# Paired exponentials and an earlier projection in the last attention steps, and 16 instead of 32 shared rows per expert

## The diff under test

- In the last 40 steps one exponential covers two PSUM banks (two steps), and its semaphore rises by two.
- The turn of the second half's first 128 channels goes from step 237 to 221, its copy from step 239 on ScalarE to step 222 on VectorE, the two projections from steps 243 and 247 to 226 and 230.
- The copy of unit 6's output (step 227) goes from ScalarE to VectorE.
- UR is 16, not 32: WIDE is 144, not 160, and CAP 272, not 288. In the M tiles each expert's 16 rows still begin at a multiple of 32 (QUAD), and the rows between them are masked. A list is LIST = 1152 rows apart, not 1024.

```diff
-UR = 32
-PER = P // UR
+UR = 16
+QUAD = 32
+PER = P // QUAD
+LIST = T + P
 CAP = 2 * P + UR
...
-NSLOT = (E * T) + P
+NSLOT = E * LIST + P
...
-            3 * STEPS + 13: (1, "combT", 0), 3 * STEPS + 15: (1, "copy", 0),
-            3 * STEPS + 19: (1, "wo", 0), 3 * STEPS + 23: (1, "wo", 1)}.items()}
+            3 * STEPS - 3: (1, "combT", 0), 3 * STEPS + 2: (1, "wo", 0), 3 * STEPS + 6: (1, "wo", 1)}.items()}
...
-                        row = (PER * e + j) * T + 2 * P
-                        sp.dma_start(xg[UR * j:UR * j + UR, x % 2], xg_d[row:row + UR, :]).then_inc(xg_in[x % 2], 16)
+                        row = (PER * e + j) * LIST + 2 * P
+                        sp.dma_start(xg[QUAD * j:QUAD * j + UR, x % 2], xg_d[row:row + UR, :]).then_inc(xg_in[x % 2], 16)
...
-                if t % 4 == 0 and t >= 8:
-                    act.wait_ge(av_ps, 16 * i + t // 4 - 1)
-                act.wait_ge(sct_ps, n + 1)
-                nc.scalar.activation(prob[:, t % 8], psum[:, score_bank(n, t)], ACT.Exp,
-                                     scale=HD ** -0.5).then_inc(exp_ready, 1)
+                if isinstance(n, int) and n >= TAIL:
+                    if t % 4 == 1:
+                        act.wait_ge(av_ps, 16 * i + t // 4 - 1)
+                    if t % 2:
+                        act.wait_ge(sct_ps, n + 1)
+                        c, bk = (t - 1) % 8, score_bank(n - 1, t - 1)
+                        nc.scalar.activation(prob[:, c:c + 2], psum[:, bk:bk + 2], ACT.Exp,
+                                             scale=HD ** -0.5).then_inc(exp_ready, 2)
+                else:
+                    ...
-                if r == (3 if isinstance(n, int) and n >= TAIL else 1) and t > 3:
+                if r == 1 and t > 3 and not (isinstance(n, int) and n >= TAIL):
                     osb_copy(u - 1, (t // STEPS - 1) % 2)
...
+                if isinstance(n, int) and n == TAIL + 6:
+                    dve.wait_ge(combT_ps, 3)
+                    V.tensor_copy(combT[:, 0], psum[:, bank(1, 0)]).then_inc(combT_ready, 1)
+                if isinstance(n, int) and n == LAST + 3:
+                    dve.wait_ge(av_ps, 8 * (UNITS - 1))
+                    V.tensor_copy(osb[:, (UNITS - 2) % 2], psum[:, 6]).then_inc(osb_ready, 1)
...
-                        o = slice(0, P) if len(es) == 1 else slice(UR * j, UR * j + UR)
+                        o = slice(0, P) if len(es) == 1 else slice(QUAD * j, QUAD * j + UR)
```

More of the change, by code:

```diff
@@ L69 @@
 C_LIST = C_TOK + TT
-NCONST = C_LIST + E
+C_SHARED = C_LIST + E
+NCONST = C_SHARED + 1
 def constants():
@@ L87, in constants @@
     c[:, C_TOK:C_TOK + TT] = np.arange(TT) * P + p[:, None]
-    c[:, C_LIST:C_LIST + E] = e * T
+    c[:, C_LIST:C_LIST + E] = e * LIST
+    c[:, C_SHARED] = p % QUAD < UR
     inv_freq = np.float32(1) / np.float32(10000) ** (np.arange(0, H, 2, dtype=np.float32) / np.float32(H))
@@ L577, in load_xg @@
                     for j in range(PER):
-                        row = (PER * e + j) * T + 2 * P
-                        sp.dma_start(xg[UR * j:UR * j + UR, x % 2], xg_d[row:row + UR, :]).then_inc(xg_in[x % 2], 16)
+                        row = (PER * e + j) * LIST + 2 * P
+                        sp.dma_start(xg[QUAD * j:QUAD * j + UR, x % 2], xg_d[row:row + UR, :]).then_inc(xg_in[x % 2], 16)
                 else:
-                    row = e * T + (P if kind == "B" else 0)
+                    row = e * LIST + (P if kind == "B" else 0)
                     sp.dma_start(xg[:, x % 2], xg_d[row:row + P, :]).then_inc(xg_in[x % 2], 16)
@@ L614, in _ @@
                     with sp.If_lt(sp.to_reg(i), more):
-                        row = sp.value_load(row_i[0:1, bass.ts(i, 1)], min_val=0, max_val=E * T)
+                        row = sp.value_load(row_i[0:1, bass.ts(i, 1)], min_val=0, max_val=E * LIST)
                         sp.dma_start(xg[:, 0], xg_d[bass.ds(row, P), :]).then_inc(more_in, 16)
@@ L767, in _ @@
                 for e in FILLS[u]:
-                    fill(e * T, (e + 1) * T)
+                    fill(e * LIST, (e + 1) * LIST)
                 if u == NQ - 1:
-                    fill(E * T, NSLOT)
+                    fill(E * LIST, NSLOT)
                 pool.wait_ge(av_ps, 8 * u + 8)
@@ L1003, in steps @@
                 u, r, n = place(i, t)
-                if t % 4 == 0 and t >= 8:
-                    act.wait_ge(av_ps, 16 * i + t // 4 - 1)
-                act.wait_ge(sct_ps, n + 1)
-                nc.scalar.activation(prob[:, t % 8], psum[:, score_bank(n, t)], ACT.Exp,
-                                     scale=HD ** -0.5).then_inc(exp_ready, 1)
+                if isinstance(n, int) and n >= TAIL:
[7 more added lines that the diff above has]
+                else:
+                    if t % 4 == 0 and t >= 8:
+                        act.wait_ge(av_ps, 16 * i + t // 4 - 1)
+                    act.wait_ge(sct_ps, n + 1)
+                    nc.scalar.activation(prob[:, t % 8], psum[:, score_bank(n, t)], ACT.Exp,
+                                         scale=HD ** -0.5).then_inc(exp_ready, 1)
                 if isinstance(n, int) and n < 4:
@@ L1391, in xgT_copy @@
                     dve.wait_ge(xgT_ready, ROWS_IN.index(TILES.index(("M", e // PER))) + 1)
-                    V.tensor_copy(xgT[:, par, :, P:], xgT_m[:, :, UR * j:UR * j + UR])
+                    V.tensor_copy(xgT[:, par, :, P:], xgT_m[:, :, QUAD * j:QUAD * j + UR])
                 turned_x(par).then_inc(xgT_ready, 1)
@@ L1423, in take_meta @@
                     pad = const[:, C_PAD:C_PAD + 1]
-                    link(V.tensor_tensor(off[:, K:], m[:, 1:2], pad, ALU.subtract))
+                    link(V.scalar_tensor_tensor(out=off[:, K:], in0=m[:, 1:2], scalar=pad, in1=const[:, C_SHARED:C_SHARED + 1],
+                                                op0=ALU.subtract, op1=ALU.mult))
                     for k in range(K):
@@ L1469, in _ @@
             link(V.tensor_reduce(tiles, cmp_j, AX.X, ALU.add))
-            V.tensor_scalar(delta, tiles, -1.0, float(T // P), ALU.mult, ALU.add)
+            V.tensor_scalar(delta, tiles, -1.0, float(LIST // P), ALU.mult, ALU.add)
             link(V.tensor_tensor(cmp, tiles.unsqueeze(1).to_broadcast([P, E, E]),
@@ L1484, in _ @@
             link(V.tensor_scalar(ex_n, ex_r, float(P), float(CAP), ALU.mult, ALU.add))
-            V.tensor_scalar(row_i, ex_n, float(E * T), None, ALU.min).then_inc(more_ready, 1)
+            V.tensor_scalar(row_i, ex_n, float(E * LIST), None, ALU.min).then_inc(more_ready, 1)
             take_meta(3)
```

## The program it belongs to

```python
x = x + attn(layernorm(x))          # RoPE; softmax attention, mixed by a gate with linear attention; then Wo
x = x + ffn(layernorm(x))

def ffn(x):
    top_v, top_i = top_k(x @ router_w.T, 2)      # 2 of 8 experts for each token
    w = softmax(top_v)
    for each expert e:
        h = silu(x @ gate_w[e].T) * (x @ up_w[e].T)
        out += w[:, e] * (h @ down_w[e].T)
```

## Where the time went without the edit

| what | value |
|---|---|
| median of three runs | 407.31 us (406.38 to 407.88) |
| the profiled execution's own time | 405.84 us |
| its span in the profile | 403.7 us |
| TensorE (PE) busy | 381.3 us, 94% |
| VectorE (DVE) busy | 245.1 us, 61% |
| ScalarE (ACT) busy | 209.5 us, 52% |
| chain that ended last, by engine | PE 62%, DVE 21%, issue 4%, ACT 4%, DMA 4% |
| granted TensorE clock, mean of the span | 0.993 |

### Its profile

One profiled execution on the slowest core, in us unless ns is written; L12 is line 12 of the kernel. 1 busy time (PEld: TensorE's weight loads), 2 busy tenths in 40 slices (PEclk: granted clock), 3 DMA queues, 4 the chain that ended last, 5 costly groups with the idle time before them and its releaser, 6 DMA issues.

```text
span 403.7 us, 9351 instructions
## 1 busy us (share of the span) xinstructions
PE 381.3 (94%) x3805; PEld 236.7 (59%) x3806; DVE 245.1 (61%) x496; ACT 209.5 (52%) x397; POOL 137.2 (34%) x137
## 2 busy tenths in 40 slices
PE   8999888999999999998989999999999999999992
PEld 3465552333333333433433334999899998997991
DVE  7887979889889898589799210776133241230310
ACT  4569656877868787466667988221111111212120
POOL 7339885130403115021137212017442212413321
PEclk9999999999999999999999999999999999999997
DMA  7326014573582919612024396602632121321342
GB/s 249 109 100 98 20 39 83 80 223 104 132 264 69 319 15 317 187 47 97 2 88 149 91 414 181 201 15 85 201 67 40 29 51 28 44 43 23 37 119 26
DMA packets 22824, 45.25 MB, mean 112 GB/s; under 512 B 4464, under 2 KB 15472, under 8 KB 21936
## 3 DMA queue, kind: packets, MB, share of 16 engines
q0 software_dynamic: 9280, 30.41, 27.0%
q1 hardware_dynamic: 13116, 14.00, 13.3%
q10 hardware_dynamic: 388, 0.27, 0.2%
HBM read 23.76 MB, written 15.59 MB: 97 GB/s over the span
## 4 chain that ended last, share of the span: by engine, by line
PE 62%; DVE 21%; issue 4%; ACT 4%; DMA 4%; POOL 2%; SPq 1%; ACTq 1%; DVEq 0%; POOLq 0%
PE psum L1515 59%; DVE mem L1197 13%; ACT mem L1007 3%; POOL xg_d L781 2%; DMA mem<-x 1%; DVE mem L1142 1%; DMA mem<-xg_d 1%; PE psum L1828 1%; DMA xg_d<-mem 1%; PE psum L1676 1%; DVE mem L1245 1%; PE psum L1702 1%; PE psum L1720 1%; ACTq L981 0%; DVE mem L1152 0%
## 5 line engine op out<-in xcount | busy, mean ns | idle before, releaser
L1515 PE MATMUL psum<-mem 98*32 98x512 bf16 (+12 forms) x3673 | 368.5, 392 | 12.8 <-DVE mem L1197 6.5
L1515 PEld LDWEIGHTS psum<-mem 98*32 98x32 bf16 (+7 forms) x3673 | 223.2, 126 | 146.1 <-ACT mem L1007 35.4
L1197 DVE TENSOR_REDUCE mem<-psum 128x1 f32<-128x1024 f32 x128 | 152.1, 1218 | 27.2 <-PE psum L1515 26.8
L1007 ACT ACTIVATE mem<-psum 128x512 f32<-128x512 f32 x256 | 138.5, 610 | 46.8 <-PE psum L1515 45.4
L1032 ACT ACTIVATE mem<-psum 128x384 f32<-128x384 f32 (+3 forms) x32 | 15.1, 471 | 72.5 <-PE psum L1515 72.5
L805 POOL DMA_INDIRECT sum_d<-mem x17 | 26.7, 1570 | 68.6 <-ACT mem L1040 48.0
L753 POOL DMA_DIRECT2D mem<-gate_up x21 | 15.4, 740 | 76.2 <-DMA mem<-mem 76.2
L1384 DVE COPY mem<-mem 128x3 f32<-128x3 f32 x18 | 3.3, 185 | 54.7 <-PE psum L1828 54.7
L1397 DVE TENSOR_TENSOR mem<-mem,psum 128x384 f32<-128x384 f32 (+3 forms) x32 | 16.8, 527 | 29.9 <-ACT mem L1035 27.9
L1040 ACT ACTIVATE mem<-psum,mem 128x256 f32<-128x256 f32 x18 | 8.5, 473 | 41.0 <-PE psum L1515 41.0
L781 POOL DMA_INDIRECT xg_d<-mem x16 | 15.9, 993 | 7.3 <-issue 4.5
(11 more groups left out here) (136 smaller groups left out, 197.1 us busy)
## 6 DMA issues: line engine op xcount, KB each, us to landing
xg_d<-mem POOLq DMA_DIRECT2D x8, 1036.0 KB, 12.1
mem<-gate_up POOLq DMA_DIRECT2D x8, 688.0 KB, 5.1
mem<-gate_up POOLq DMA_DIRECT2D x8, 624.0 KB, 6.9
mem<-down POOLq DMA_DIRECT2D x4, 1024.0 KB, 9.2
mem<-mem SPq DMA_DIRECT2D x54, 64.0 KB, 2.8
mem<-mem SPq DMA_DIRECT2D x18, 128.0 KB, 4.5
mem<-xg_d SPq DMA_DIRECT2D x16, 129.5 KB, 2.2
mem<-x SPq DMA_DIRECT2D x4, 256.0 KB, 4.3
```

Of the source, the lines that this page charges most:

```text
L1007: nc.scalar.activation(prob[:, t % 8], psum[:, score_bank(n, t)], ACT.Exp, scale=HD ** -0.5).then_inc(exp_ready, 1)
L1197: V.tensor_reduce(mx[:, par, k:k + 1], banks(2 * (k % 2), 2), AX.X, ALU.max).then_inc(max_ready, 1)
L1515: return nc.tensor.matmul(*a, **k)
```

## A guess before measuring

TensorE was taken to bound most of both touched stages. From 407.3 us, 2 us off for the last attention steps and 4.3 us for narrower expert matmuls gave 401.0 us, range 398.6 to 404.2.

## On the chip

The edit saved 1.4% of the run time.

The changed kernel takes 401.23 us, the median of four runs (400.35 to 402.51); the kernel before, over the same number, takes 407.14 us (406.38 to 407.88). The ratio is 0.9857, with a 95% interval of 0.9824 to 0.9890. The profiled execution has a span of 398.2 us where the one of before had 403.7.

What follows compares the result with a forecast made beforehand.

Steps and rivals of the forecast that it cites:

- 4.3 us in the expert stage: Expert stage B tiles: 352 matmuls narrowed from 160 to 144 columns, 4.7 us by price, of which 4.3 us counted.
- The first term: Last 40 attention steps: copies moved to VectorE and paired exponentials gain 2 us, 1 to 3, after TensorE takes part back.
- The forecast's step: Expert stage B tiles: 0.83 ns a column, so a matmul falls from 0.133 to 0.120 us, 4.7 us over 352.
- Its cut to 4.3 us: Expert stage: 4.7 us lowered to 4.3, as 0.120 us a matmul lies just above the 0.118 us weight-load pace.
- each pair spare 0.07 to 0.13 us: Last 40 attention steps, ScalarE: a fixed cost of 0.07 to 0.13 us spared in each of 20 pairs.
- TensorE take part of this back: Last 40 attention steps: TensorE's work is the same and nearly always busy, so part of ScalarE's saving is lost.
- The way to slower that was named: End loop: an expert over 272 rows reloads weights and makes one more tile, near 435 us; slower overall had chance 0.13.

## Review

### Why the total was right and one of its two terms was not

The prediction gave 401.0 us for a measured 401.23, as 407.3 less 2 us in the attention steps and less 4.3 us in the expert stage. That the total was met is luck. The first term was worth nothing. Against these 2 us stand 0.38 us by which the expert stage gained more than was counted, 0.8 us of small differences elsewhere, and the scatter of executions: the two traces are 5.5 us apart, the medians 5.9.

**The main cause of the gain is the narrower tiles of the expert stage.** There 352 matmuls went from 160 to 144 columns. The stretch from the first to the last of them fell from 70.94 to 66.26 us, 4.68 us, which is 13.3 ns for each. With the attention steps put back as they were and only the 16 rows kept, the kernel took 401.78 us, with a span of 398.4 us, where the whole change has 398.2 and the kernel before 403.7. The forecast's step was a price of 0.83 ns a column, taken from tiles in which TensorE never waited: 352 x 16 x 0.83 ns = 4.7 us, right to the tenth. Its cut to 4.3 us, for weight loads taken to pace at 0.118 us, was not needed. That pace divided the length of a row by its count, with the last one's own run in it; from start to start those loads stand 0.111 us apart. The matmuls stood 0.135 us apart from start to start (the median) and now stand 0.122 us apart. The forecast had 0.133 and 0.120, each 2 ns short, as it took 0.241 us for a matmul of 256 columns in the same tile where these start every 0.215 us; the difference of 13 ns came out all the same.

**Small things beside it.** The way from the attention's end to the first of these matmuls became 0.40 us shorter. In it lies a wait of TensorE ahead of the turn of the shared rows: 0.66 us before, which the profile puts down to their loads, and 0.17 us after, put down to ScalarE. The other kernels with 16 rows took 0.03 to 0.65 us less than before on this way, so this part varies with the execution. The rest of the expert stage gave 0.15 us. The part before the attention's last steps, which the change doesn't touch, differed by 0.18 us.

**The step that failed is the 2 us of the last 40 attention steps.** They took 23.12 us before and 23.13 us after. The forecast had ScalarE's copies leave, each pair spare 0.07 to 0.13 us, and TensorE take part of this back. Three things were off in it:

- A pair spares 0.038 us, where the forecast put 0.07 to 0.13, a size that no row of the kernel before shows: single exponentials start every 0.477 us and undisturbed pairs every 0.916. The 0.498 us that the forecast had for a single one divided the length of a row by its count, with the last one's own run in it. The page "ScalarE: Activation LUTs" of the Trainium skill (section "What ACT_TABLE_LOAD costs") gives an activation with immediate scale and bias 186 ns and 0.833 ns an element and lets neighbours overlap by about 93 ns, by which a pair would spare an estimated 93 ns. One of 512 elements lasts 0.60 us here and agrees with the first figure within 0.02 us, and the pair's saving doesn't agree: neighbours of 512 overlap by 0.60 - 0.477 = 0.12 us, so there is less to spare.
- The copies and the early projections do gain: with single exponentials kept and both of these moved, the steps took 22.14 us, 0.98 us less than before. The copies alone gave 0.33 us of that, though they held ScalarE for 0.93 us; its waits for TensorE rose from 2.0 to 2.4 us in their place.
- Pairs then cost 0.99 us on top. In this kernel a pair begins only when both its scores are there, and gives both banks back only when it ends. There are four banks, so TensorE has no third pair to go on with. The reading that fits the traces is that pieces of other work on TensorE thus reach ScalarE as waits. ScalarE's waits for TensorE were 3.3 us with pairs and 1.7 us with single exponentials, the rest of the kernel being equal. The turn of 128 rows ahead of the experts came with no visible wait in the one, and with waits of 0.35 and 0.29 us behind it in the other.

With the projections late and the copies on ScalarE, pairs came out even (23.18 against 23.12 us), so the loss belongs to the two together. That the hand-over is the cause is argued from these waits: the late start of a pair and the late return of its banks were not tried apart, nor which of the early pieces on TensorE a pair bears worst.

**TensorE did not bound these steps alone.** The forecast said that TensorE was nearly always busy there and would take back part of the gain. All was taken back, and only in part because TensorE was full. With exponentials of half the length TensorE came to the first matmul of 128 columns behind the last scores in 20.93 us from the start of step 216, where the whole change took 22.40 us and the kernel with single exponentials 21.42. Up to the turn of unit 6's output, where the early projections lie, the three took 9.83, 10.01 and 9.83 us: there TensorE set the pace. Behind it they took 11.10, 12.39 and 11.59 us, and most of what pairs cost, 0.80 us, lies there. The Trainium skill says in "Perfetto Trace Analysis" (section "Identifying the Most-Contended Engine") that the busy share of TensorE's matmuls is not a good measure of how close it is to its roofline, as pipelined instructions look smaller in the trace. The trace agrees that it is a poor measure, but here it reads too full: 21.70 us busy of 22.40 for matmuls that are through in 20.93 us when ScalarE is quicker.

**The way to slower that was named did not come up.** It was an expert with over 272 rows, for whom the loop at the end would make one more tile. No expert's list ran over 272 rows: from the last matmul to the end the span is 7.61 us, as in the kernel before with 7.71, and no further tile stands in the trace. The inputs settle this, not the profile of before.

The change would be better without its pairs: with single exponentials and all else kept, the span was 398.0 us, the attention steps 0.99 us shorter, and the time 400.15 us (ratio to before 0.9846, 0.9805 to 0.9888). The intervals of the two ratios overlap, so the whole-run times do not separate the two; the stretch of the trace does.

### What to carry to other kernels

In a stage where TensorE goes without a gap, the cost of a column read from the trace and multiplied by the columns removed is a forecast that holds; here no cut was needed, as the 0.122 us of the result stayed above the 0.111 us pace of the weight loads. In a stage where two engines pass buffers to and fro, sum neither engine's savings by itself: ask how far the producer can run ahead after the change, as fewer and larger hand-overs spare fixed cost and lose slack. Before an engine's busy share is taken for its bound, shorten the other engine's work, look whether the stage shortens too, and cut the stage at the instructions of the engine in question.

### What was not expected of the hardware

- Exponentials of one bank that follow one another start every 0.477 us, though each lasts 0.60 us alone. One over two banks lasts 1.026 us and undisturbed ones start every 0.916 us. So joining two spares 0.038 us, though the part of one that doesn't grow with its elements is 0.17 us (0.60 less the 0.426 us by which the longer one lasts longer).
- fp32 matmuls of 144 columns started every 0.122 us, not far above the 0.111 us at which weight loads of 128 columns follow one another, and still gained the full 13 ns against 160 columns.
